# Row-wise convolution outputs with channel sums on GpSimd, their transposes in phase two, and the first P V of a sequence one projection later

## The diff under test

- Convolution outputs stay in rows: VectorE reduces them into `dsq[:, T % 2, 0]`, a `pilot` is subtracted (for each channel the mean of the first tile's 128 rows, from one product with a matrix of 1/128), and the deviations are stored to DRAM. The transposes of phase one (two per tile) are gone, with ScalarE's bias copies and VectorE's statistics.
- Channel sums: for the first 60 tiles GpSimd subtracts the pilot, squares, and adds deviations and squares to `csum`. For the last group VectorE subtracts and squares. TensorE then sums over rows by products with a column of 1/8192 (`channel_sums`), and four small VectorE operations and GpSimd's make scale and bias.
- Phase two transposes each group's deviations on TensorE (`conv_columns`, eight transposes) into PSUM banks 6 and 7, from which ScalarE takes the gelu. `F_BANK` and `I_BANK` have one bank each in place of two.
- In the first group of each sequence P V of tile 0 moves from half-stage 1 to half-stage 2, between its two projections.
- There is one more half-stage at the end; the store of the convolution outputs lies one half-stage later.

The setup, the allocation of tiles, the removed calls of `conv_stats` and changes that only follow from these are left out.

```diff
@@ -51,7 +51,7 @@
 HALF = 8
-HALVES = HALF * (NG + 1) + 4
+HALVES = HALF * (NG + 1) + 5
 VQK = ("v", "q", "k")
@@ -116,9 +116,15 @@
         attention = [("pv", pv_tile(H), j) for j in range(chunks(pv_tile(H)))]
-    items = stages(H) + attention if H % HALF < 2 else attention + stages(H)
-    if due(H, 4) is not None:
-        items.append(("x", due(H, 4)))
+    g, h = divmod(H, HALF)
+    opening = 0 < g <= NG and GROUP * (g - 1) % TILES == 0
+    if opening and h == 1:
+        attention = []
+    items = stages(H) + attention if h < 2 else attention + stages(H)
+    if opening and h == 2:
+        items.insert(len(attention) + len(stages(H)) // 2, ("pv", pv_tile(H - 1), 0))
+    if due(H, 4) == 0:
+        items.append(("x", 0))
     return items
@@ -165,7 +171,9 @@
         chan_s = keep("chan_s", [P, 2, 3], F32)
-        bn_all = keep("bn_all", [P, TS, 2, 6], F32)
+        csum = keep("csum", [P, 2, 2 * P], F32)
+        dsq = keep("dsq", [P, 2, 2, 2 * P], F32)
+        rowmean = keep("rowmean", [P, 1], F32)
         expo = keep("expo", [P, 8], F32)
@@ -315,7 +326,16 @@
         x_ev = sig("x_ev")
-        bn_ok = sig("bn_ok")
+        dev_ok = sig("dev_ok")
+        dsq_ok = sig("dsq_ok")
+        csum_ok = sig("csum_ok")
+        sums_ps, bn_off = sig("sums_ps"), sem("bn_off")
+        dev_last, sq_last = sig("dev_last"), sig("sq_last")
+        OWN = TS - GROUP
+        def deviation_of(T):
+            return (dev_ok, T) if T < OWN else (dev_last, T - OWN)
@@ -391,8 +411,10 @@
         HT_BANK, XT_BANK = psum[:, 2, :], psum[:, 3, :]
-        F_BANK = [psum[:, n, :] for n in (4, 5)]
-        I_BANK = [psum[:, n, :] for n in (6, 7)]
+        F_BANK, I_BANK = psum[:, 4, :], psum[:, 5, :]
+        X_BANKS = psum[:, 6:8, :].rearrange("p b (t r n) -> p (b t) r n", t=2, r=2)
+        S_BANK = psum[:, 5, :]
+        ct_ps = sig("ct_ps")
         OUT, IN = 0, 1
@@ -448,18 +470,19 @@
                 def store_xc(T):
-                    sp.wait_ge(x_ev.sem, x_ev.at(T))
-                    sp.dma_start(xc_d[T], xcT[:, T % 2].rearrange("p r n -> p (r n)")).then_inc(xc_out[T % 2].sem, 16)
+                    signal, i = deviation_of(T)
+                    sp.wait_ge(signal.sem, signal.at(i))
+                    sp.dma_start(xc_d[T], dsq[:, T % 2, 0, :]).then_inc(xc_out[T % 2].sem, 16)
...
-                    for lag, move in ((-1, load_residual), (2, store_x1), (4, store_h2), (5, store_xc)):
+                    for lag, move in ((-1, load_residual), (2, store_x1), (4, store_h2), (6, store_xc)):
                         if due(H, lag) is not None:
...
-                    need(sp, gelu_ok, -1 if k < 2 else gelu_at(GROUP * (k - 2) + 3))
+                    need(sp, ct_ps, k - 2)
                     for n in range(2):
@@ -614,12 +637,11 @@
-                def conv_transposes(T):
+                def pilot_mean(T):
                     bank = take_m(("x", T))
                     pe.wait_ge(xc_ok.sem, xc_ok.at(2 * T + 1))
-                    for r in range(2):
-                        mm = nc.tensor.transpose(bank[:, P * r:P * (r + 1)], xcs[:, T % 2, P * r:P * (r + 1)], idn[:])
-                    mm.then_inc(x_ps.sem, 1)
+                    pe.wait_ge(setup_pool, 3)
+                    nc.tensor.matmul(bank[:, 0:2 * P], avg[:], dsq[:, T % 2, 0, :], start=True, stop=True).then_inc(x_ps.sem, 1)
@@ -643,10 +665,41 @@
                         else:
-                            conv_transposes(*at)
+                            pilot_mean(*at)
+                def conv_columns(k):
+                    pe.wait_ge(xc_in[k % 2].sem, xc_in[k % 2].at(k // 2))
+                    need(pe, gelu_ok, -1 if k < 1 else gelu_at(GROUP * (k - 1) + 3))
+                    for j in range(GROUP):
+                        for s in range(2):
+                            mm = nc.tensor.matmul(X_BANKS[:, j, s, :], xcg[:, k % 2, j, s, :], idn[:], is_transpose=True,
+                                                  start=(j % 2 == 0 and s == 0), stop=(j % 2 == 1 and s == 1), skip_group_check=True)
+                    mm.then_inc(ct_ps.sem, 1)
+                def channel_sums():
+                    def add(src, m, s, first, last):
+                        return nc.tensor.matmul(S_BANK[:, 2 * m + s:2 * m + s + 1], src[:, m, P * s:P * (s + 1)], rowmean[:],
+                                                start=first, stop=last, skip_group_check=True)
+                    pe.wait_ge(vo_lo.sem, vo_lo.at(TS - 1))
+                    pe.wait_ge(s_ev.sem, s_ev.at(chunk_at(TS, 0) - 1))
+                    pe.wait_ge(csum_ok.sem, csum_ok.at(OWN - 1))
+                    for m in range(2):
+                        for s in range(2):
+                            add(csum, m, s, m + s == 0, False)
+                    for T in range(OWN, TS):
+                        for m, ready in ((0, dev_last), (1, sq_last)):
+                            pe.wait_ge(ready.sem, ready.at(T - OWN))
+                            for s in range(2):
+                                mm = add(dsq[:, T % 2], m, s, False, T == TS - 1 and m + s == 2)
+                        mm.then_inc(sums_ps.sem, 1)
...
                 pe.wait_ge(lin_lo, 1)
+                pe.wait_ge(o_ev.sem, o_ev.at(TS - 1))
+                conv_columns(0)
+                channel_sums()
@@ -670,6 +723,8 @@
                 for i in range(TS + LAG_OUT):
+                    if i % GROUP == 0 and i // GROUP + 1 < TS // GROUP:
+                        conv_columns(i // GROUP + 1)
                     if live(i, -1):
@@ -679,8 +734,8 @@
                         pe.wait_ge(hT_lo.sem, hT_lo.at(m))
-                        need(pe, tf_ok, m - 2)
-                        expand(F_BANK[m % 2], h2T[:, m % 2], full_ps)
+                        need(pe, tf_ok, m - 1)
+                        expand(F_BANK, h2T[:, m % 2], full_ps)
                     if live(i, 0):
@@ -757,17 +812,10 @@
-                def conv_out(T):
-                    if T == 0:
-                        act.wait_ge(chan_in, 16)
+                def pilot_out(T):
                     act.wait_ge(x_ps.sem, x_ps.at(T))
-                    need(act, xc_out[T % 2], T // 2 - 1)
-                    need(act, bn_ok, T - 2)
-                    for r in range(2):
-                        i = nc.scalar.activation(xcT[:, T % 2, r, :], m_bank(("x", T))[:, P * r:P * (r + 1)],
-                                                 ACT.Identity, bias=chan_s[:, r, 0:1])
-                    i.then_inc(x_ev.sem, 1)
+                    nc.scalar.activation(pilot[:], m_bank(("x", T))[:, 0:2 * P], ACT.Copy).then_inc(x_ev.sem, 1)
@@ -838,10 +886,10 @@
                     slot = k % 2
-                    act.wait_ge(xc_in[slot].sem, xc_in[slot].at(k // 2))
+                    act.wait_ge(ct_ps.sem, ct_ps.at(k))
                     need(act, lg_ps, 2 * GROUP * (k - 1) - 1)
                     for s in range(2):
-                        i = nc.scalar.activation(xa[:, slot, j0:j1, s, :], xcg[:, slot, j0:j1, s, :], ACT.Gelu, bias=bn_bi[:, s:s + 1],
+                        i = nc.scalar.activation(xa[:, slot, j0:j1, s, :], X_BANKS[:, j0:j1, s, :], ACT.Gelu, bias=bn_bi[:, s:s + 1],
                                                  scale=bn_sc[:, s:s + 1])
@@ -1018,15 +1066,23 @@
                         dve.wait_ge(pr_ok.sem, pr_ok.at(2 * T + r))
-                        need(dve, x_ps, T - 2)
-                        nc.vector.tensor_reduce(xcs[:, T % 2, P * r:P * (r + 1)], prod[:].rearrange("p (g f) -> p g f", f=4),
+                        need(dve, xc_out[T % 2], T // 2 - 1)
+                        if T < OWN + 2:
+                            need(dve, csum_ok, T - 2)
+                        else:
+                            dve.wait_ge(sums_ps.sem, sums_ps.at(T - 2 - OWN))
+                        nc.vector.tensor_reduce(dsq[:, T % 2, 0, P * r:P * (r + 1)], prod[:].rearrange("p (g f) -> p g f", f=4),
                                                 AX.X, ALU.add).then_inc(xc_ok.sem, 1)
-                def conv_stats(T):
-                    for r in range(2):
-                        wait_apart(dve, x_ev, x_ev.at(T))
-                        i = nc.vector.bn_stats(bn_all[:, T, r, :], xcT[:, T % 2, r, :])
-                    i.then_inc(bn_ok.sem, 1)
+                    if T >= OWN:
+                        deviations(T)
+                def deviations(T):
+                    dve.wait_ge(xc_ok.sem, xc_ok.at(2 * T + 1))
+                    nc.vector.tensor_tensor(dsq[:, T % 2, 0, :], dsq[:, T % 2, 0, :], pilot[:], ALU.subtract).then_inc(dev_last.sem, 1)
+                    dve.wait_ge(dev_last.sem, dev_last.at(T - OWN))
+                    nc.vector.tensor_tensor(dsq[:, T % 2, 1, :], dsq[:, T % 2, 0, :], dsq[:, T % 2, 0, :], ALU.mult) \
+                        .then_inc(sq_last.sem, 1)
@@ -1152,10 +1207,16 @@
                             .then_inc(fw_lo, 1)
-                dve.wait_ge(bn_ok.sem, bn_ok.at(TS - 1))
-                for s in range(2):
```

(67 more changed lines are left out.)

## What the kernel has to compute

```python
x = x + layernorm(attention(layernorm(x)))      # x: (4, 2048, 512) f32, causal, one head, relu on q, k, v and output
x = x + layernorm(ffn(layernorm(x)))

def gated_bottleneck(x2d, conv_w, conv_b, gamma, beta, lin_w, lin_b):    # x2d: (8192, 512), g = 128 channels
    xc = einsum('ngf,gf->ng', x2d.reshape(n, g, 4), conv_w) + conv_b
    mean = mean(xc, axis=0)                      # over all 8192 rows
    var = mean((xc - mean) ** 2, axis=0)
    xn = (xc - mean) * rsqrt(var + 1e-5) * gamma + beta
    return gelu(xn) @ lin_w.T + lin_b            # (8192, 512)

def ffn(x):                                      # two bottlenecks, "out" and "in"
    score_out, score_in = softmax(gated_bottleneck(x, out...)), softmax(gated_bottleneck(x, in...))
    out_branch = (x @ weight) * (score_out where among its row's 32 largest, else 0)
    in_branch = (x * (score_in where among its row's 32 largest, else 0)) @ weight
    return out_branch + in_branch + bias
```

## Where the time went without the edit

| | |
|---|---|
| median of three runs | 2,117.8 us (2,115.78 to 2,118.58) |
| profiled execution, its own time | 2,120.68 us |
| its span in the trace | 2,118.9 us |
| TensorE busy (PE) | 2,006.6 us, 95% |
| VectorE busy (DVE) | 1,510.1 us, 71% |
| ScalarE busy (ACT) | 1,150.7 us, 54% |
| GpSimd busy (POOL) | 939.4 us, 44% |
| mean granted clock of TensorE | 0.983 of full speed |

### Profiler output for the unedited kernel

How to read it: one execution, slowest core, us unless ns; L and a number is a source line. 1 busy time by engine, 2 the same in 40 slices (tenths; PEclk the granted TensorE clock), 3 DMA queues, 4 the chain that set the end, 5 groups by cost and what they waited for, 6 DMA issues and landing times. The chain is left out here.

```text
span 2118.9 us, 30913 instructions
## 1 busy us (share of the span) xinstructions
PE 2006.6 (95%) x9340; PEld 933.3 (44%) x9340; DVE 1510.1 (71%) x3440; ACT 1150.7 (54%) x2412; POOL 939.4 (44%) x1133
## 2 busy tenths in 40 slices
PE   8999999999999999999999999958999999999995
PEld 4444444444444444444444444423444444444442
DVE  6666554676646467555467655568999999999993
ACT  5444333354434354443335433325888888888885
POOL 2222212132121231311123211123899999999998
PEclk9999999999999999999999999977999999999997
DMA  6334333444242524434334422550232233223322
GB/s 180 85 85 104 77 93 71 106 112 106 72 103 64 106 79 116 106 71 101 71 98 112 98 69 56 127 140 25 71 95 85 85 96 99 85 85 99 96 75 70
DMA packets 301595, 194.87 MB, mean 92 GB/s; under 512 B 223858, under 2 KB 241394, under 8 KB 301428
## 3 DMA queue, kind: packets, MB, share of 16 engines
q1 hardware_dynamic: 301428, 192.88, 34.7%
HBM read 82.69 MB, written 58.72 MB: 67 GB/s over the span
## 5 line engine op out<-in xcount | busy, mean ns | idle before, releaser
L555 PE MATMUL psum<-hT,w_hi 128*128 128x512 f16 (+1 forms) x1544 | 459.3, 380 | 0.0
L555 PE MATMUL psum<-v,pT 128*128 128x512 f16 x1632 | 364.2, 380 | 5.1 <-DMA pT<-phl 5.0
L555 PE MATMUL psum<-kT,qT 128*128 128x512 f16 (+3 forms) x1920 | 363.4, 347 | 0.0
L555 PE MATMUL psum<-hT,w_lo 128*128 128x512 f16 (+1 forms) x772 | 292.9, 379 | 0.0
L555 PEld LDWEIGHTS psum<-kT,qT 128*128 128x128 f16 x1920 | 180.8, 98 | 175.4
L727 ACT ACTIVATE raw<-psum,bqkv_s 128x512 f32<-128x512 f32 x192 | 131.3, 684 | 224.4 <-PE psum L555 222.0
L1226 POOL TENSOR_SCALAR ve<-mv 128x1 f32<-128x1 f32 x64 | 20.8, 324 | 508.7 <-DVE mv L1000 508.2
L555 PEld LDWEIGHTS psum<-v,pT 128*128 128x128 f16 x1632 | 159.3, 98 | 196.2 <-issue 8.1
L1180 DVE MAX8 c<-cut 128x8 f32<-128x512 f32 x384 | 244.6, 678 | 0.0
L738 ACT ACTIVATE sS<-sS,nm 128x128 f32<-128x128 f32 (+7 forms) x64 | 76.9, 1201 | 288.5 <-DVE nm L974 288.5
L555 PEld LDWEIGHTS psum<-hT,w_hi 128*128 128x128 f16 x1544 | 151.5, 98 | 173.3
(11 more groups left out here) (117 smaller groups left out, 3722.1 us busy)
## 6 DMA issues: line engine op xcount, KB each, us to landing
xg<-x SPq DMA_DIRECT2D x64, 256.0 KB, 5.1
xr<-x SPq DMA_DIRECT2D x64, 256.0 KB, 3.0
x_scratch<-xr SPq DMA_DIRECT2D x64, 256.0 KB, 2.3
h_scratch<-hb SPq DMA_DIRECT2D x64, 256.0 KB, 3.2
h<-h_scratch SPq DMA_DIRECT2D x64, 256.0 KB, 3.5
x<-x_scratch SPq DMA_DIRECT2D x64, 256.0 KB, 2.9
out<-zn SPq DMA_DIRECT2D x64, 256.0 KB, 3.2
xc_scratch<-xcT SPq DMA_DIRECT2D x64, 128.0 KB, 2.1
```

The lines of the kernel that those rows point to most:

```text
L555: mm = nc.tensor.matmul(outp, stat(a), mov(c), start=(n == 0 and k == 0), stop=(n == total - 1 and k == 2))
```

## Expected

TensorE was taken as the bound up to about 1,404 us, VectorE behind that. Sum: 2,117.8 - 13.6 + 0.4 - 4.5 - 2 = 2,098.1 us; predicted 2,098 us, range 2,092 to 2,106.

## Measured

The edit hardly moved the run time (-0.17%).

| | before | after |
|---|---|---|
| median | 2,117.3 us (18 runs, 2,115.2 to 2,121.0) | 2,114.1 us (18 runs, 2,109.9 to 2,117.8) |
| ratio after / before | | 0.9983, 95% interval 0.9976 to 0.9989 |
| profiled execution, own time / span | 2,120.68 / 2,118.9 us | 2,117.77 / 2,116.0 us |
| PE, DVE, ACT, POOL busy | 2,006.6, 1,510.1, 1,150.7, 939.4 us | 2,013.6, 1,513.2, 1,114.1, 1,109.3 us |

The kernel became 0.17% faster, 3.2 us by the medians, where 2,098 us had been predicted: 16 us less. Single executions of one kernel lie several us apart, and both traces are of long ones: the profiled execution of before took 3.4 us more than its median, that of after 3.7 us more, the slowest of its 18. So the traces are read for where things stand and the medians for how much they are worth.

The account below looks back on a forecast made before the run.

Parts of the forecast that it names:

- 4.5 us of waits: Phase one: three waits for transposed probabilities, 5.0 us together, each shorter than the projection put ahead (2.6 us); 4.5 us off.
- the seam: Last row sum to first gelu, 8.5 us before; despite new VectorE passes for the last two tiles, about 2 us shorter.
- 62 pairs of transposes: Phase one, TensorE: two transposes per tile go, 0.22 us a pair, 13.6 us for 62 tiles in the bound stretch.
- the new averaging product: Phase one, TensorE: one added product of 256 columns in fp32, estimated at 0.4 us more.
- all have room in phase one: Phase one: GpSimd's three more operations per tile, with four fewer on ScalarE and VectorE, fit; no term in the sum.
- Phase two does not change: Phase two: eight transposes per four tiles, 0.9 us of TensorE against some 3 us idle; VectorE stays the bound.
- The strongest way to the other side: GpSimd's new operations delay VectorE by its port; TensorE waits some 2 us in 15 groups, about 2,128 us; slower 0.04.

## Review

### Why the prediction was wrong

It said 2,098 us (2,092 to 2,106); the kernel took 2,114.1. The main cause is GpSimd's channel sums: they hold VectorE up where the chain to TensorE has no slack. With these sums cut to 2 columns and nothing else changed the kernel took 2,105.1 us, so they cost 9.0 of the 16 us. The rest of the miss is two savings that did not come: 4.5 us of waits and about 2 us at the seam.

- **TensorE bounds phase one, and 62 pairs of transposes at 0.22 us leave it.** Right. Laying the starts of P V (the product of transposed probabilities and v) side by side, the lead over the kernel before grows by 0.44 us for every two tiles. With the sums cut to 2 columns TensorE was 16.1 us ahead at the last but one tile. The 60 pairs that stand ahead of that point, less the new averaging product (0.43 us), account for 12.5 us of it, 0.6 us less of waits, 1.7 us of slow products that no longer followed the first wait and a start 1.1 us earlier (at 104 to 105 us into the span) for the rest, all but 0.2. The 1.7 us are a matter of the single execution; by the medians that kernel is 12.6 us faster than the kernel before.
- **"GpSimd gets three more operations per tile, ScalarE and VectorE lose four; all have room in phase one."** This is the step that failed. Shares of 44% and 71% said nothing of the moment. In the first group of a sequence the rows of scores are at their shortest and TensorE comes round soonest to the fourth tile's P V, which waited already for its transposed probabilities (2.20, 1.24 and 1.60 us). Two tiles' sums there stretched VectorE's passes (four normalisations from 1.90 to 3.15 us, one more pass from 0.69 to 1.21). The probabilities came 1.9 us late, the waits grew from 5.0 to 10.3 us, and behind these waits, of 3.15 us and more, TensorE mostly ran at a lower granted clock (0.59 of full, a mix of 2.4 and 1.2 GHz, in the four microseconds behind one of them). Between the profiled executions of the kernel after and of the one with small sums that is 5.9 us of waits and 4.7 us of slow products. The waits recur from trace to trace within 0.5 us; the slow products do not: from the P V that waits to that of the next tile, the three stretches of a trace with whole sums were together 3.1, 4.7 (the kernel after) or 8.4 us longer than with small sums, the waits left out. So of the 9.0 us between the medians some 5.9 are waits, and the other 3, as an estimate by subtraction, are what the clock costs in a typical execution.
- **Another order in GpSimd's queue did not help.** Computing one tile's sums earlier, with the same work, freed the four normalisations (1.91 us) and gave 2,115.0 us, as other passes of VectorE were held up in their place. In the trace of the kernel after GpSimd is idle for 2.32 us behind its sums and waits for VectorE's statistics, so its own queue was not the brake. Whether a third order would do better is open.
- **The first P V of a sequence one projection later saves 4.5 of 5.0 us of waits.** Wrong, and it could have been read from the timeline: the waits stand at the fourth tile (445, 794 and 1,141 us), which the change does not move. With this P V put back alone the kernel took 2,113.7 us, the same.
- **The seam, from the end of phase one to the first gelu, is 2 us shorter.** Wrong. From the last attention bias on it is 2.0 us shorter (1,404.74 to 1,427.67 us before, 1,404.86 to 1,425.83 after). But VectorE bounds the last stage too, and the new passes for tiles 60 and 61 stand ahead of that point. From P V of tile 62 to the first gelu it was 44.8 us before and 45.2 with the change, in four traces in which the last P V waited for 0, 0, 1.79 and 2.54 us and ran at the full clock. Cutting VectorE's passes for the four tiles to 2 columns shortened it by 1.8 us, the sum of what all four lost.
- **Phase two does not change.** Right: 691.2 us from the first gelu to the end before, 690.2 after.
- **"The strongest way to the other side"**, GpSimd holding VectorE up by its port, was the right mechanism with the wrong extent: some 2 us in each of 15 groups were priced, and it reached TensorE in 3, as 1.2, 1.9 and 2.1 us more of waiting and the slow clock behind.

Without the two savings that were never there, the sum would have been 2,104.6 us; the kernel with small sums took 2,105.1. That the two agree within 0.5 us is in part luck, as single executions spread by more. The last wait of the profiled execution, 4.18 us at tile 63, looked like a second large loss. With phase two's first loads issued later it vanished from the trace and the median stayed at 2,114.0 us: where that wait was 2.54 us or less and the clock full, VectorE's own work covered it.

The Trainium skill, "SBUF — State Buffer", section "Who interferes with whom", has it that VectorE and GpSimd contend for a shared pair of ports when VectorE runs a two-port mode or reads two SBUF inputs, and that the later of the two blocks. By that rule the traces agree on which passes are held up: `tensor_scalar` on SBUF went from 0.55 to 1.49 us and a pass with two SBUF inputs from 0.69 to 1.21 while GpSimd's channel sums ran, while the evictions of scores, which read PSUM, took 0.69 us beside the sums as elsewhere. Whether one engine blocks the other wholly they do not tell.

### What to carry to other kernels

Work put on an idle GpSimd can be paid on VectorE too. Price it by what VectorE does at that moment, and look for the stretch in which VectorE feeds the bound engine with least slack; a wait that is already there, however short, marks it. Before crediting a reordering with a wait, find the instruction that waits by its time and tile, since a row that sums the waits of a whole group of instructions does not name it. And compare two traces by the start of the same piece of work: a lead that grows evenly and drops at a few places names both the gain and the losses. But price a loss by the medians, or find it in a second trace: the largest wait in this kernel's trace stood in no other, and taking it away won nothing.

### What the runs showed of the hardware

- In fp32, two 128x128 transposes took 0.22 us of TensorE's stream at full clock, though each is listed with 0.27 us.
- Twelve products of P V behind waits of 1.08 to 2.00 us ran at full speed (2.75 us). Behind waits of 2.20 to 3.85 us they took 4.0 to 5.3 us in all cases but one: with only P V of tile 0 put back, those behind a wait of 3.38 us took 2.75 us, at a granted clock of 1.00. So the length of the wait alone does not say what the clock will cost. In the trace of the kernel after, a wait that grew by 1.9 us cost 3.6 in all at tile 35: 1.9, and 1.7 in the twelve products behind it.
- GpSimd's own operations stretched as well: the subtraction on 256 columns took 0.72 us alone and up to 1.19 us beside VectorE, the addition on 512 columns 1.26 and up to 1.60.
